# Shorter waits in the edge sort, the logit maxima and the attention of a graph network, and edge dots shared between VectorE and ScalarE

**Trace summary.** The page is one execution under the profiler, slowest core; times in us unless marked ns, Lnnn a source line. Parts: engine busy times, 40 slices in busy tenths (PEclk is TensorE's granted clock), DMA queues, the critical chain, the costliest instruction groups (busy, mean ns, idle before and its releaser), DMA issues. The chain is left out here.

```text
span 4169.8 us, 85095 instructions
## 1 busy us (share of the span) xinstructions
PE 3259.6 (78%) x18482; PEld 2414.3 (58%) x18483; DVE 2529.3 (61%) x7454; ACT 1719.6 (41%) x5557; POOL 1134.8 (27%) x908
## 2 busy tenths in 40 slices
PE   5555556988888867999743336899997899998988
PEld 4333335888887765767532225787886344544455
DVE  7999998987876763244588887777665200000454
ACT  1555553344445542011398866777763000000111
POOL 1788888888888300101000000000000000000002
PEclk9999999999999988999855558999998899999999
DMA  2444443677779864757666544433331443542047
GB/s 101 112 114 111 112 110 81 181 216 227 243 237 285 297 240 134 211 172 211 170 208 184 177 129 153 142 121 121 105 94 46 149 148 110 200 149 77 1 172 266
DMA packets 437986, 658.36 MB, mean 158 GB/s; under 512 B 98732, under 2 KB 294167, under 8 KB 437762
## 3 DMA queue, kind: packets, MB, share of 16 engines
q1 hardware_dynamic: 354306, 526.63, 40.6%
q10 hardware_dynamic: 53040, 121.95, 8.1%
q0 software_dynamic: 30544, 8.56, 2.9%
HBM read 440.04 MB, written 216.02 MB: 157 GB/s over the span
## 5 line engine op out<-in xcount | busy, mean ns | idle before, releaser
L1015 POOL DMA_INDIRECT slots<-all_B,put_index x800 | 1043.1, 1304 | 343.0 <-issue 240.5
L1897 POOL MEMSET c_T<- 128x28 f32 x1 | 0.2, 152 | 1972.2 <-POOLq L141 1972.2
L2445 DVE TENSOR_TENSOR upd_pre<-upd_po,upd_bias 125x512 f32<-125x512 f32 x25 | 17.3, 691 | 621.3 <-PE upd_po L2376 621.3
L1261 ACT ACTIVATE lm_raised<-lm_hot,srt_words 128x125 f32<-128x125 bf16 x1200 | 356.3, 385 | 79.1 <-DVE lm_top L1176 64.0
L989 PE MATMUL put_ps<-put_right_in,put_left_in 128*128 128x125 f32 x2380 | 331.2, 287 | 60.9 <-ACT put_left_in L848 59.9
L1296 PE MATMUL lm_ps<-lm_v,lm_node 125*128 x1220 | 170.1, 184 | 263.0 <-DVEq L1163 93.6
L2020 PE MATMUL att_ps<-att_right,att_left 128*125 128x125 f32 x2380 | 312.8, 285 | 67.7 <-ACT att_right L2041 55.5
L989 PEld LDWEIGHTS put_ps<-put_right_in,put_left_in 128*128 128x128 f32 x2380 | 291.0, 195 | 87.9 <-ACT put_left_in L848 73.0
L2020 PEld LDWEIGHTS att_ps<-att_right,att_left 128*125 128x125 f32 x2380 | 284.1, 191 | 92.4 <-issue 82.4
L2094 DVE SCALAR_TENSOR_TENSOR att_power<-soft_negated,srt_words,att_far 128x125 f32 (+1 forms) x1190 | 320.1, 344 | 3.6 <-ACT att_right L2041 3.3
L1598 PE MATMUL c_po<-c_halves,c_T 125*125 125x512 f32 x1250 | 320.1, 405 | 0.0
(11 more groups left out here) (394 smaller groups left out, 5760.3 us busy)
## 6 DMA issues: line engine op xcount, KB each, us to landing
c_T<-counts SPq DMA_DIRECT2D x255, 312.5 KB, 3.4
pair<-put_T ACTq DMA_DIRECT2D x125, 625.0 KB
hot<-put_hot SPq DMA_DIRECT2D x480, 160.0 KB
att_ring<-hot SPq DMA_DIRECT2D x240, 320.0 KB
gio_T<-pair SPq DMA_DIRECT2D x60, 1250.0 KB, 6.0
all_A<-in_edge_attr_dram SPq DMA_DIRECT2D x100, 448.0 KB
lm_planes<-src_rows SPq DMA_DIRECT2D x123, 320.0 KB, 3.8
counts<-put_T ACTq DMA_DIRECT2D x125, 312.5 KB
```

The lines of the kernel that those rows point to most:

```text
L1015: nc.gpsimd.indirect_dma_start(slots, bass.IndirectOffsetOnAxis(index[:, C * g + j:C * g + j + 1], 0), stage[:, C * g + j, :], None).then_ ...
L1261: ins = nc.scalar.activation(raised[:, j % 2, c * P:(c + 1) * P], hot[:, j, c * S:c * S + P], ACT.Copy, scale=logit[:, ds(G * g + c, 1)])
```

**Old kernel.**

| what | value |
|---|---|
| median of 3 runs | 4177.86 us (4176.6 to 4184.24) |
| the profiled execution | 4171.53 us, span 4169.8 us |
| busy TensorE / VectorE / ScalarE / GpSimd | 78% / 61% / 41% / 27% of the span |
| first loop of the front | from about 120 to 665 us |
| logit phase | from about 2045 to 2500 us |
| attention phase | from about 2510 to 3190 us |

**Task.**

```python
h = x @ W                                   # graph convolution, twice
out = segment_sum(h[src] * norm[:, None], dst)

h = x @ Wn.T + bn                           # attention
e = edge_attr @ We.T + be
a = leaky_relu(sum((h[src] + e) * attn), 0.01)
m = segment_max(a, dst)
a = exp(a - m[dst]);  a = a / segment_sum(a, dst)[dst]
out = relu(segment_sum(h[src] * a[:, None], dst))
```

**Modification.** In the front, four of the eight edge dots of a group stay fused multiply-and-sum instructions; the other four become one VectorE product whose four sums are taken by ScalarE. In the logit phase there are four lift buffers in place of two, the expansion for a later group is placed inside the wait of the logit chain, the first two lifts of a block are joined by one maximum in place of a copy and a maximum, and the loop over blocks is unrolled by five with one bound carried over. In the attention there are three mask buffers in place of two, and a mask waits for the exponents of one group earlier. In the convolutions the picks of the heavy rows are two instructions in place of 25, their compacting products stand between the first block's products, and that block adds its heavy rows last.

```diff
     def __call__(self, ins):
+        self.begin(ins)
+        self.end()
+    def begin(self, ins):
         self.n += 1
         ins.then_inc(self.sem, 1)
+    def end(self):
         self.eng.wait_ge(self.sem, self.start + self.n)
...
 # phase_front, VectorE
-                    for c in range(C):
-                        ins = v.tensor_tensor_reduce(prod[:, h, c, :], ea[:, h, c, :], f["vrow"][:, :], 1.0, 0.0, ALU.mult, ALU.add,
-                                                     dot[:, u, c:c + 1])
-                    ins.then_inc(dotted, 1)
+                    for c in range(C // 2):
+                        v.tensor_tensor_reduce(ea[:, h, c, :], ea[:, h, c, :], f["vrow"][:, :], 1.0, 0.0, ALU.mult, ALU.add,
+                                               dot[:, u, c:c + 1])
+                    v.tensor_tensor(prod[:, u, :, :], ea[:, h, C // 2:C, :], f["vrow"][:, :].unsqueeze(1).to_broadcast([P, C // 2, DE]), ALU.mult
+                                    ).then_inc(dotted, 1)
...
 # phase_front, ScalarE
                     act.wait_ge(dotted, g + 1 + HEAD)
+                    for c in range(C // 2):
+                        ins = nc.scalar.activation(prod[:, u, c, :], prod[:, u, c, :], ACT.Copy, accum_out=dot[:, u, C // 2 + c:C // 2 + c + 1])
+                    ins.then_inc(added, 1)
+                    act.wait_ge(added, g + 1 + HEAD)
...
 # phase_logits
-        raised, top8, tops = s.sb("raised", [L, 2, G * P]), s.sb("top8", [L, G * P]), negated
+        raised, top8, tops = s.sb("raised", [L, RING, G * P]), s.sb("top8", [L, G * P]), negated
...
-                def total(chain, g):
+                def total(chain, g, between=lambda: None):
                     dve.wait_ge(looked, g + 3)
-                    chain(v.tensor_reduce(z[:, :], ps[:, ds((g % PZ) * 512, 3 * G)].rearrange("p (c t) -> p c t", t=3), AX.X, ALU.add))
+                    chain.begin(v.tensor_reduce(z[:, :], ps[:, ds((g % PZ) * 512, 3 * G)].rearrange("p (c t) -> p c t", t=3), AX.X, ALU.add))
+                    between()
+                    chain.end()
...
-                    dve.wait_ge(grouped, g + 2)
-                    if first:
-                        ins = v.tensor_copy(top8[:, :], lift)
+                    if second:
+                        dve.wait_ge(joined, d + 1)
+                        v.tensor_tensor(top8[:, :], lift(g - 1), lift(g), ALU.max).then_inc(grouped, 2)
                     else:
-                        ins = v.tensor_tensor(top8[:, :], top8[:, :], lift, ALU.max)
-                    ins.then_inc(grouped, 1)
+                        dve.wait_ge(grouped, g + RING)
+                        v.tensor_tensor(top8[:, :], top8[:, :], lift(g), ALU.max).then_inc(grouped, 1)
...
-                    expand(g + 3)
                     dve.wait_ge(ready, g + 2)
-                    total(chain, g + 2)
+                    total(chain, g + 2, lambda: expand(g + 3))
                     logits(chain, g + 2)
-                    greater(g, first)
...
+                def maxima(d, g0, g1):
+                    step(g0)
+                    step(g0 + 1)
+                    greater(d, g0 + 1, True)
+                    with dve.Fori(g0 + 2, g1) as g:
+                        step(g)
+                        greater(d, g, False)
+                    dve.wait_ge(grouped, g1 + RING)
...
+                with dve.Fori(0, HALF) as i:
+                    g1 = bound(HALF * i)
+                    for m in range(HALF):
+                        g0, g1 = g1, bound(HALF * i + m + 1)
+                        dve.sem_inc(passed, 1)
+                        maxima(HALF * i + m, g0, g1)
...
 # phase_conv, TensorE
-                for b in range(NB):
-                    ins = t_.matmul(ph[0:HEAVY, 0:width], chosen[b], H[:, b, 0:width], start=(b == 0), stop=(b == NB - 1))
-                ins.then_inc(gathered, 1)
...
                             if d == 0:
-                                pe.wait_ge(split, PB * q + t + 1)
+                                ins = t_.matmul(ph[0:HEAVY, 0:width], chosen[b], H[:, b, 0:width], start=(b == 0), stop=(b == NB - 1))
+                                if b == NB - 1:
+                                    ins.then_inc(gathered, 1)
+                                pe.wait_ge(split, b + 1)
...
+                        if d == 0 and q == PIECES - 1:
+                            ins = add_heavy(d, h, True)
...
 # phase_conv, VectorE
-                for b in range(NB):
-                    ins = v.tensor_scalar(chosen[b], k["iota"][0:P, 0:HEAVY], k["rank"][:, b:b + 1], None, ALU.is_equal)
+                for part, blocks in ((flat, range(min(IN_X, NB))), (more, range(IN_X, NB))):
+                    if len(blocks) > 0:
+                        w = len(blocks)
+                        ins = v.tensor_tensor(part[:, 0:HEAVY * w].rearrange("p (b j) -> p b j", j=HEAVY),
+                                              k["iota"][0:P, 0:HEAVY].unsqueeze(1).to_broadcast([P, w, HEAVY]),
+                                              k["rank"][:, blocks[0]:blocks[0] + w].unsqueeze(2).to_broadcast([P, w, HEAVY]), ALU.is_equal)
...
 # phase_weighted
+FARS = 3
-            far, power = s.sb("far", [L, 2, G * S], bf16), s.sb("power", [L, PARTS, W, P])
-            measured, powered = s.sem("measured"), s.steps("powered", PARTS, PARTS, head=1)
+            far, power = s.sb("far", [L, FARS, G * S], bf16), s.sb("power", [L, PARTS, W, P])
+            measured, powered = s.sem("measured"), s.steps("powered", PARTS, PARTS, head=FARS)
...
-                    powered.freed(dve, g, PARTS - 1)
+                    powered.after(dve, g - 2, PARTS - 1)
                     measure(g + 1)
```

More of the change, by code:

```diff
@@ L511, in phase_front @@
         af = A[:, :, :].rearrange("p b n -> p (b n)")
-        ea, prod = (af[:, 1600 + 2048 * q:3648 + 2048 * q].rearrange("p (h c n) -> p h c n", h=2, c=C) for q in range(2))
+        ea = af[:, 1600:3648].rearrange("p (h c n) -> p h c n", h=2, c=C)
+        prod = af[:, 3648:5696].rearrange("p (h c n) -> p h c n", h=4, c=C // 2)
         K = 2 * NB + 3
@@ L543, in phase_front @@
         counted, carried, negated, looked = (b.sem(n) for n in ("counted", "carried", "negated", "looked"))
-        highs, lows, ranked, staged = (b.sem(n) for n in ("highs", "lows", "ranked", "staged"))
+        highs, lows, ranked, staged, added = (b.sem(n) for n in ("highs", "lows", "ranked", "staged", "added"))
         sent = k["sent"]
@@ L724, in _ @@
                 place(chain, TURNS - 1, 2)
+                dve.wait_ge(staged, GP + HEAD)
                 chain = Chain(dve, list_chain)
@@ L832, in turn @@
                             rank(i - (u < 1), (u - 1) % 4, 0)
-                for sem in (highs, lows, ranked, staged):
+                for sem in (highs, lows, ranked, staged, added):
                     act.sem_inc(sem, HEAD)
@@ L1169, in logits, with lift, greater @@
                     v.tensor_scalar(at, z[:, :], floor[:, :], None, ALU.subtract).then_inc(ready, 1)
-                def greater(g, first):
-                    lift = raised[:, ds(g % 2, 1), :].rearrange("p a n -> p (a n)")
+                def lift(g):
+                    return raised[:, ds(g % RING, 1), :].rearrange("p a n -> p (a n)")
+                def greater(d, g, second):
                     dve.wait_ge(lifted, g + 4)
-                    dve.wait_ge(grouped, g + 2)
-                    if first:
-                        ins = v.tensor_copy(top8[:, :], lift)
-                    else:
-                        ins = v.tensor_tensor(top8[:, :], top8[:, :], lift, ALU.max)
-                    ins.then_inc(grouped, 1)
+                    if second:
+                        dve.wait_ge(joined, d + 1)
+                        v.tensor_tensor(top8[:, :], lift(g - 1), lift(g), ALU.max).then_inc(grouped, 2)
+                    else:
+                        dve.wait_ge(grouped, g + RING)
+                        v.tensor_tensor(top8[:, :], top8[:, :], lift(g), ALU.max).then_inc(grouped, 1)
                 chain = Chain(dve, chain_sem)
@@ L1196, in _ @@
                 chain(v.tensor_copy(floor[:, :], bank(7)[:, 256:257]))
-                for sem, head in ((summed, PZ), (grouped, 2), (joined, 1), (expanded, 2)):
+                for sem, head in ((summed, PZ), (grouped, RING), (joined, 1), (expanded, 2)):
                     dve.sem_inc(sem, head)
@@ L1208, in _, with step, bound @@
                 dve.sem_inc(passed, 1)
-                def step(g, first):
+                def step(g):
                     chain = Chain(dve, chain_sem, n + 3 * g)
-                    expand(g + 3)
                     dve.wait_ge(ready, g + 2)
-                    total(chain, g + 2)
+                    total(chain, g + 2, lambda: expand(g + 3))
                     logits(chain, g + 2)
-                    greater(g, first)
                     assert chain.n == 3
[L1219 to L1226, removed]
+                def bound(d):
```

(35 more changed lines are left out.)

**Predicted.** Phases end one before the next, so gains add; VectorE bounds the front, ScalarE then paces attention. Front 25, logits 52, attention 23 and convolutions 6 make 106 us off 4177.86, about 4072 us, between 4035 and 4115.

**Effect.** Slower: a run takes 1.0% more time than it did.

The changed kernel takes 4220.46 us (median of 6 runs, 4217.08 to 4223.69), the kernel before 4177.15 us in the same comparison: a ratio of 1.0102, with a 95% interval of 1.0089 to 1.0115. It is 43 us slower. Its profiled execution has a span of 4218.1 us, 48.3 us more than before.

What follows compares the result with a forecast made beforehand.

Steps and rivals of the forecast that it cites:

- the compacting products were mostly hidden: Convolutions: the compacting products were already mostly hidden; with the earlier splitting, 3 us each, 6 in all.
- an earlier start of the splitting by fewer picks: Convolutions: fewer picks let the splitting start earlier, 3 us for each convolution, 6 in all.
- the removal of VectorE's 32.7 us wait inside the chain: Logits: VectorE loses this wait and 25 copies, so it should keep up with ScalarE; phase gain 52 us.
- ScalarE's wait of 64.0 us behind the copy: Logits: four buffers let ScalarE's lifts run through; the gain of 52 us is taken a little below this wait.
- VectorE's gap of some 0.45 us a group: Attention: VectorE waits before masks for its own last exponent; the third buffer removes that; capped gain 23 us.
- VectorE bounds the loop: Front, first loop: VectorE sets the pace, 54.98 us busy in a window of 60, ScalarE 31.92.
- ScalarE takes the four sums within its slack: Front: with the sums ScalarE comes to 4.4 us against a turn of some 5.3, off the path.
- The term of VectorE's work: Front: four fewer fused dots free 0.84 us, the product adds 0.6; 0.25 us times 100 groups, 25 us.
- The other side: Front: longer ScalarE turn delays ranks VectorE waits for, some 0.8 us a group, 80 us; near 4200 us; slower 0.03.

**Why the prediction was wrong.**

The prediction was a gain of 106 us, to 4072 us; the kernel became 43 us slower. The cause is two reorderings. The compacting products (25 in plain float32, which gather the rows of the heavy nodes) were alternated one by one with the count products of the first block (counts times features, in the type float32r). This held TensorE at a granted clock of 0.50 through the first block of both convolutions, 47 us a block, from the first pick of its heavy rows to the first read of its sums, in place of 23 and 24: the convolutions grew by 49 us. And the expansion of a group moved behind VectorE's wait for TensorE put TensorE's products into VectorE's own turn, 3.55 us a group in the middle of a block in place of 2.94: the logit phase grew by 35 us. The front gained 43 us, which both losses together more than took back. With the expansion alone put back the kernel took 4170.85 us, with the compacting products alone put back 4163.83, with both 4118.51, which is 1.4% under the kernel before (ratio 0.9859, interval 0.9843 to 0.9876).

**Convolutions (forecast: 6 us less; measured: 49 us more).** The step that failed is "the compacting products were mostly hidden". They were, in the kernel before: 25 in a row while VectorE split the blocks. Only the number of products was carried over to the new order, not their cost in it. In the kernel before, the granted clock went from 0.50 to 0.99 within the row of compacting products; in the changed kernel it stayed at 0.50 for as long as the two kinds alternated, and was 1.00 again in the first window of count products alone. With the compacting products still inside the block, but five of them in a row ahead of every five count products, it rose, the block took 23.5 us, and the kernel 4167.89 us (one run). The Trainium skill, on its page TensorE: Matmul & The Clock Gate, section A second HAM failure mode: psum-queue depth-cycling, tells of short idles between groups of products that make the clock swing between its two levels. Here it did not swing but stayed at 0.50, and no run here shows such an idle by itself. The busy column is no help, at 5.00 of 5 us all the while. The Trainium skill's page Perfetto Trace Analysis, section Tensor Engine Instruction (MATMUL, LD_WEIGHTS), says that the end of a product in a profile is an estimate; in these traces the spacing of the products' starts (1.71 us a pair against 0.73 in runs of five) and the clock show what the busy time doesn't. The other term, an earlier start of the splitting by fewer picks, was near its 3 us a convolution: with the compacting products put back alone, the first block took 21.6 us in place of 23.2 in the first convolution and 21.4 in place of 24.0 in the second.

**Logits (forecast: 52 us less; measured: 35 us more, and 15 less with the expansion ahead of the wait).** Two steps failed. First, moving the expansion was taken only as the removal of VectorE's 32.7 us wait inside the chain. That wait did go, but the wait for TensorE just before it went from 4.0 to 74.0 us: TensorE cannot begin on a group before the group's tile is expanded, and the expansion now began only after TensorE's last result was in. Second, ScalarE's wait of 64.0 us behind the copy was taken as what four buffers give back. The copy came late because VectorE, at 2.94 us a group and 2.48 us for each block's reduction, is itself what the phase goes by: for 120 groups and 25 blocks that makes an estimated 415 us. With four buffers and the expansion ahead, ScalarE waits 68.8 us for logits in place of 79.1 us, most of them for the copy, and the phase takes 412.0 us in place of 426.8. The name on ScalarE's wait changed far more than its size.

**Attention (forecast: 23 us less; measured: 3.5 us more).** The step that failed is putting VectorE's gap of some 0.45 us a group down to the exponents of the group just ended. The changed kernel waits for those of one group earlier and has a third mask buffer, and the gap is nearly the same. From the timeline of the kernel before, and of the changed one:

```profile
2806.67 0.49 DVE L2083 TENSOR_SCALAR att_far<-att_ring  x1 [0.46 <-DVE att_power L2094]
```

```profile
2849.61 0.49 DVE L2121 TENSOR_SCALAR att_far<-att_ring  x1 [0.42 <-DVE att_power L2132]
```

The name behind the arrow is the instruction that ended last, not what held up the next. In both programs the turn of the group loop and the instructions that form the mask's address stand at this place; in the changed kernel two address instructions take 0.17 and 0.08 of these 0.42 us. That such work fills the gap is read from the trace; it was not tried alone. Of the 105.3 us that VectorE stood before the masks, moreover, only 43.6 bore the exponents' name; 51.4 named no engine at all, and are 51.0 with the change.

**Front (forecast: 25 us less; measured: 43 us less).** The mechanism was right: VectorE bounds the loop, ScalarE takes the four sums within its slack (48.46 us of 60 busy), and the scatter behind it costs nothing of the gain, since the second loop takes 851.0 us against 850.3. The term of VectorE's work was right too: four dots at 0.21 us against a product at 0.60 make 0.24 us a group, about 25 us in 100 groups. The rest is one instruction that the change does not touch, a small scaling of the slots, from each kernel's view of that line (duration in ns, shortest/median/longest; first and last start):

```profile
L670 DVE TENSOR_SCALAR put_chk<-put_spot x50: 174/590/619, 111.8 to 655.5; 125x16 f32<-125x16 f32 x50
```

```profile
L678 DVE TENSOR_SCALAR put_chk<-put_spot x50: 174/174/176, 110.9 to 612.4; 125x16 f32<-125x16 f32 x50
```

In all it took 28.0 us before and 8.7 after, another 19 us, which is what was left. The trace shows what it met: GpSimd's instructions that issue the scatter. First the kernel before, then the changed one:

```profile
415.81 1.17 POOL L1015 DMA_INDIRECT slots<-all_B,put_index  x1 [0.31 <-issue]
...
416.37 0.58 DVE L670 TENSOR_SCALAR put_chk<-put_spot 125x16 f32<-125x16 f32 x1
```

```profile
410.27 1.18 POOL L1028 DMA_INDIRECT slots<-all_B,put_index  x1 [0.30 <-issue]
...
411.65 0.17 DVE L678 TENSOR_SCALAR put_chk<-put_spot 125x16 f32<-125x16 f32 x1
```

In the kernel before, 47 of the 50 executions took over 0.2 us. Each of them began 0.54 to 0.89 us into an instruction of GpSimd's and ended 0.02 to 0.03 us before that instruction did, whatever length this gave it (0.26 to 0.62 us). In the changed kernel 47 of the 50 begin outside any such instruction. So VectorE was, by the trace, held until GpSimd was through; no run tries this alone. The forecast had nothing of it: these 19 us come of where VectorE's new turn falls against GpSimd's, and are luck.

**The other side.** The prediction named, as the strongest way to a slower kernel, ranks that come late from a longer ScalarE turn in the front. That did not happen: between 150 and 590 us ScalarE still waited 67.4 us for VectorE (before 207.8). The time it gave, near 4200 us, was close to the outcome by luck, for a reason that had no part in it.

**What to carry to other kernels.**

When an instruction is moved into another engine's wait to fill it, follow what the moved instruction releases: if the next result of that other engine hangs on it, the wait becomes a loop between the two, and the turn grows by the other engine's time. Products of different kinds on TensorE belong in runs: five of each cost here 0.73 us a pair, near the 0.68 that a pair makes in long rows of either kind (an estimate from the rows of the kernel before), and one of each in turn cost 1.71. An engine that waits for a buffer gains little from more of them where the one that frees it is what the stage goes by; add up that engine's own turn first.

**What the runs showed of the hardware that was not expected.**

- A stream of products alternating float32 (256 columns) and float32r (512 columns) ran at a granted clock of 0.50 (1.2 of 2.4 GHz) for over 40 us, the last 25 of them with no wait for another engine; with runs of five of each the clock was 1.00 in the block's second window of 5 us. Why the alternation holds it down is open.
- At a change of kind the weight load started only as the product before it ended (1612.60 us against 1612.67 by the profile); a pair cost 0.25 us more than the halved clock explains.
- One VectorE instruction of 16 elements a partition took 590 ns in the median in one program and 174 to 176 ns in another, with the same operands. The slow executions all began more than 0.5 us into an instruction by which GpSimd issues an indirect transfer, and ended with it.
